# Routed experts on one core: five of six 128-row transposes moved from TensorE to VectorE in 32x32 blocks, and the weighed output to ScalarE

## The chip, the cores and the metric

One Trainium2 chip, one of its cores. The metric is the device time of one execution in microseconds, the median of three runs of the kernel. TensorE (PE), VectorE (DVE), ScalarE (ACT), GpSimd (POOL) and SyncE (SP) run their own instruction streams and wait for each other by semaphores.

## What is computed

A language-model block: adaptive token embedding of 16 x 256 tokens with width 256, a path-attention layer, and a mixture of experts, all in f32. The change touches the last of them only, cut here to what matters:

```python
gate = jnp.einsum('bsd,ed->bse', x, Wg) + routing_bias
_, top_idx = jax.lax.top_k(gate, K)                    # K = 4 of E = 8
...
out = _swiglu(x, Ws1, Ws2, Ws3)                        # shared expert
h1 = jnp.einsum('bsd,ehd->ebsh', x, W1)                # H = 682
h2 = jnp.einsum('bsd,ehd->ebsh', x, W2)
eo = jnp.einsum('ebsh,edh->ebsd', jax.nn.sigmoid(h1) * h1 * h2, W3)
out = out + jnp.einsum('ebsd,bse->bsd', eo, weights)
```

## The kernel before

The kernel runs its stages one after the other: embedding and projections, attention, then routing with the shared expert (`route_and_share`), and last the routed experts (`experts`, line 1896), the stage that the change touches. Routing has written, per expert, lists of token numbers with their weights; the experts' stage goes through them in NTILES = 135 tiles of 128 tokens each, padded per expert. All weights of the eight experts are in SBUF by then (W12, W3).

For one tile n the work is:

- GpSimd gathers 128 rows of the normed input from DRAM into `xs` with an indirect DMA (`gather`, L1962 to L1967). `xs` is one buffer. VectorE has copied the list of rows into `gidx` before (`tokens_in`, L2060).
- TensorE transposes xs in two pieces into the PSUM tile `pX` (`rows_T`, L1996 to L2001), and ScalarE copies it to `xT` (L2106).
- TensorE multiplies xT by the first factor's weights into `pH` and by the second's into `pV` (`up`, L2003 to L2008), each 682 columns in two halves of HH = 341.
- ScalarE takes silu of pH into `sl` (L2111), VectorE multiplies sl by pV into `g`, 128 tokens by 682 features (`hidden_of`, L2070 to L2074).
- TensorE transposes g in NHT = 6 parts of HT = 114 features into `pT` (`hidden_T`, L2010 to L2016). ScalarE copies four parts to `hT` (L2116), VectorE the other two (`features`, L2076 to L2079).
- TensorE multiplies the six parts by W3 into `pD` (`down_of`, L2018 to L2024), VectorE scales pD by each token's weight `wcol` into `y` (`weighed`, L2081 to L2085), and GpSimd adds y to rows of the sum in DRAM with a second indirect DMA, waits for it to land, and only then goes on (`add`, L1969 to L1978). The list of rows `sidx` and the weights `wcol` are two column copies on VectorE (`tokens_out`, L2062 to L2068).

The order on each engine is written out by hand. TensorE's step n (L2029 to L2040) is: up into pH for n, hidden_T(n-1), rows_T(n+1), up into pV for n, down_of(n-1). VectorE's loop is features(n), tokens_in(n+3), hidden_of(n+1), tokens_out(n), weighed(n). ScalarE's is silu_of(n+1), features(n), rows_T(n+2). GpSimd's is gather(n+3), add(n). In tokens_in and tokens_out the number of the tile is read from SBUF into a register (`value_load`), as the list differs from tile to tile. A signal that is waited for with k = 0 is one of the tile before: `wait(dve, n, added, 0)` is passed when add(n-1) has landed.

What follows one after the other through two tiles, then: y(n) is added; when the add has landed, GpSimd issues gather(n+4); TensorE takes those rows up in rows_T(n+4) in its step n+3, behind which it goes on to up into pV and to down_of(n+2).

Of the kernel before, what the change touches and what calls it, by code (L numbers as in the profile page):

```python
# [5 lines left out]
P = 128  # L6
# [3 lines left out]
ALU = mybir.AluOpType  # L10
ACT = mybir.ActivationFunctionType
X = mybir.AxisListType.X
DS = bass.ds

B, T, D = 16, 256, 256
# [16 lines left out]
E1, HF, HT, NHT = 9, 682, 114, 6  # L32
NE, TOPK = 8, 4
NTE = NT
NTILES = TOPK * NT + NE - 1
# [30 lines left out]
def wait(eng, it, signal, k):  # L66

    eng.wait_ge(signal.sem, signal.at(it, k))  # L68
# [634 lines left out]
def attend(nc, sems, loaded, consts, F_d, tm_d, n_d, x_d, h_d, wo, h2_d):  # L703
# [14 lines left out]
    SL = NP2 * NCH  # L718
    HH = 2
    with ExitStack() as ctx:  # L720
# [8 lines left out]
        Fs = sb("Fs", [P, NP2, NG, NA, 2, P])  # L729
        Qb = sb("Qb", [P, NP2, NG, NA, HH, P])  # L730
        Wb = sb("Wb", [P, NP2, NG, NA, 4, HH, CH])
        Fw = sb("Fw", [P, NG, NA, P])
        Fwb = sb("Fwb", [P, NG, NA, 4, HH, CH])
        NPs = sb("NPs", [P, 4, NG, NA, CH])
# [12 lines left out]
        lpA, lpB = sb("lane_prod_A", [P, 2048]), sb("lane_prod_B", [P, 1024])  # L747
        Xb = sb("Xb", [P, NP2, 4, NG, NA, HH, CH])

# [1146 lines left out]
def experts(nc, sems, loaded, consts, before, empty, W12, W3, w_in, tile, expert, xn_d, acc_d, slot_d, out):  # L1896
# [3 lines left out]

    HH = HF // 2
    with ExitStack() as ctx:
        sb, ps = sbufs(nc, ctx), psums(nc, ctx)

# [2 lines left out]
        def sig(name, per=1):  # L1909
            signals.append(Signal(nc, sems, "p5_" + name, per))  # L1910
            return signals[-1]

        slots = sb("slots", [P, NE * NTE + 1, 2])
        ident5 = sb("ident5", [P, P])
        gidx = sb("gidx", [P, 1], I32)
        sidx = sb("sidx", [P, 1], I32)
        wcol = sb("wcol", [P, 1])
# [1 line left out]
        xs = sb("xs", [P, D])  # L1919
        xT = sb("xT5", [P, KC, P])  # L1920
        sl = sb("sl5", [P, 2, HH])
        g = sb("g5", [P, NHT * HT])
        hT = sb("hT5", [HT, NHT, P])
        y = sb("y5", [P, D])

        pH = ps("pH5", [P, 2, 512])
        pV = ps("pV5", [P, 2, 512])
        pT = ps("pT5", [P, 2, 512])
        pX = ps("pX5", [P, 512])
        pD = ps("pD5", [P, 512])  # L1930

        g_in, s_in, w_col = sig("g_in"), sig("s_in"), sig("w_col")
        gathered = Signal(nc, sems, "p5_gathered", 16, first=0)
        adding = Signal(nc, sems, "p5_adding", 16, first=0)
        added = sig("added")
        moved, carried, xt_p, xt, silu, hidden, up_h, down = [signal.onward(rises) for signal, rises in before]
        up_v, ht_p, ht_a, ht_v, scaled = sig("up_v"), sig("ht_p"), sig("ht_a"), sig("ht_v"), sig("scaled")
        done = sig("done")
        block = ctx.enter_context(nc.Block())

# [49 lines left out]
        @block.tensor  # L1990
        def _(pe):
            mm = nc.tensor.matmul
            pe.wait_ge(consts.sem, consts.count(4))
            pe.wait_ge(w_in.sem, w_in.count(16 * 2 * B))

            def rows_T(n):  # L1996
                pe.wait_ge(gathered.sem, n * 16 + 16)
                wait(pe, n, xt, 0)
                for c in range(KC):
                    last = pe.transpose(pX[:, c * P:(c + 1) * P], xs[:, c * P:(c + 1) * P], ident5[:])  # L2000
                last.then_inc(xt_p.sem, 1)  # L2001

            def up(n, e, m, bank, signal):  # L2003
                for i in range(2):
                    for c in range(KC):
                        last = mm(bank[:, i, 0:HH], xT[:, c, :], W12[:, DS(e, 1), c, m, i * HH:(i + 1) * HH].rearrange("p o n -> p (o n)"),  # L2006
                                  start=(c == 0), stop=(c == KC - 1))
                last.then_inc(signal.sem, 1)  # L2008

            def hidden_T(n):  # L2010
                wait(pe, n, hidden, 1)
                wait(pe, n, ht_a, 0)
                wait(pe, n, ht_v, 0)
                for t in range(NHT):
                    last = pe.transpose(pT[0:HT, t // 4, t % 4 * P:(t % 4 + 1) * P], g[:, t * HT:(t + 1) * HT], ident5[:])  # L2015
                last.then_inc(ht_p.sem, 1)  # L2016

            def down_of(n, e):  # L2018
                wait(pe, n, ht_a, 1)
                wait(pe, n, ht_v, 1)  # L2020
                wait(pe, n, scaled, 0)
                for t in range(NHT):
                    last = mm(pD[:, 0:D], hT[:, t, :], W3[:, DS(e, 1), t, :].rearrange("p o n -> p (o n)"), start=(t == 0), stop=(t == NHT - 1))  # L2023
                last.then_inc(down.sem, 1)  # L2024

            def expert_of(n):
                return pe.value_load(expert[0:1, DS(n, 1)], min_val=0, max_val=NE - 1)

            def step(n, last):  # L2029
                e = expert_of(n)  # L2030
                wait(pe, n, xt, 1)
                wait(pe, n, silu, 0)
                up(n, e, 0, pH, up_h)
                if last is not None:
                    e_last = expert_of(last)
                    hidden_T(last)
                rows_T(n + 1)
                up(n, e, 1, pV, up_v)
                if last is not None:
                    down_of(last, e_last)  # L2040

            rows_T(0)
            step(0, None)
            with pe.Fori(0, NTILES - 1) as it:
                step(it + 1, it)
            hidden_T(NTILES - 1)
            down_of(NTILES - 1, expert_of(NTILES - 1))

        @block.vector
        def _(dve):  # L2050
            dve.wait_ge(loaded.sem, loaded.count(16 * 2))
            dve.wait_ge(consts.sem, consts.count(4))
            def tile_of(n):
                return dve.value_load(tile[0:1, DS(n, 1)], min_val=0, max_val=NE * NTE)  # L2054

            def tokens_in(n):

                if not isinstance(n, int) or n > 0:
                    dve.wait_ge(gathered.sem, n * 16)
                dve.tensor_copy(gidx[:], slots[:, DS(tile_of(n), 1), 0]).then_inc(g_in.sem, 1)  # L2060

            def tokens_out(n):  # L2062

                wait(dve, n, added, 0)
                t = tile_of(n)
                dve.tensor_copy(sidx[:], slots[:, DS(t, 1), 0]).then_inc(s_in.sem, 1)  # L2066
                wait(dve, n, scaled, 0)
                dve.tensor_copy(wcol[:], slots[:, DS(t, 1), 1]).then_inc(w_col.sem, 1)  # L2068

            def hidden_of(n):  # L2070
                wait(dve, n, up_v, 1)
                wait(dve, n, silu, 1)
                wait(dve, n, ht_p, 0)
                dve.tensor_tensor(g[:, 0:HF].rearrange("p (i n) -> p i n", i=2), sl[:], pV[:, :, 0:HH], ALU.mult).then_inc(hidden.sem, 1)  # L2074

            def features(n):  # L2076
                wait(dve, n, ht_p, 1)
                wait(dve, n, down, 0)
                dve.tensor_copy(hT[:, 4:NHT, :], pT[0:HT, 1, 0:(NHT - 4) * P].rearrange("p (t n) -> p t n", n=P)).then_inc(ht_v.sem, 1)  # L2079

            def weighed(n):  # L2081
                wait(dve, n, down, 1)
                wait(dve, n, w_col, 1)
                wait(dve, n, added, 0)
                dve.tensor_scalar(y[:], pD[:, 0:D], wcol[:, 0:1], None, ALU.mult).then_inc(scaled.sem, 1)  # L2085

            tokens_in(0)
            tokens_in(1)
            tokens_in(2)
            hidden_of(0)  # L2090
            with dve.Fori(0, NTILES - 1) as it:
                features(it)
                tokens_in(it + 3)
                hidden_of(it + 1)
                tokens_out(it)
                weighed(it)
            tokens_out(NTILES - 1)
            features(NTILES - 1)
            weighed(NTILES - 1)

        @block.scalar
        def _(act):
            def rows_T(n):
                wait(act, n, xt_p, 1)
                wait(act, n, up_v, 0)
                act.activation(xT[:].rearrange("p c n -> p (c n)"), pX[:, 0:D], ACT.Copy).then_inc(xt.sem, 1)  # L2106

            def silu_of(n):
                wait(act, n, up_h, 1)
                wait(act, n, hidden, 0)  # L2110
                act.activation(sl[:], pH[:, :, 0:HH], ACT.Silu).then_inc(silu.sem, 1)  # L2111

            def features(n):
                wait(act, n, ht_p, 1)
                wait(act, n, down, 0)
                act.activation(hT[:, 0:4, :].rearrange("p t n -> p (t n)"), pT[0:HT, 0, :], ACT.Copy).then_inc(ht_a.sem, 1)  # L2116

            load_table(act, True)
            rows_T(0)
            silu_of(0)  # L2120
            rows_T(1)
            with act.Fori(0, NTILES - 1) as it:
                silu_of(it + 1)
                features(it)
                rows_T(it + 2)
            features(NTILES - 1)

# [79 lines left out]
```

## Time and profile before

| | us |
|---|---|
| median of 3 runs | 2870.88 (2862.73 to 2872.56) |
| the profiled execution | 2875.85 |
| its span, first to last instruction | 2874.1 |
| TensorE busy | 2506.1 (87%) |
| VectorE busy | 1364.7 (47%) |
| GpSimd busy | 1186.0 (41%) |
| ScalarE busy | 876.0 (30%) |

The experts' stage runs from about 1745 us of the span to its end. Start times in the rows are in microseconds from the start of the span, durations in microseconds in the timeline and in nanoseconds (mean of one) in the grouped view. PE is TensorE's matmuls, PEld its weight loads; one f32 matmul of the program is two of the profile, so that up has 8 and down 12. The ends of matmuls are modelled.

### The profile page before, as it was taken

The page shows a single profiled execution, that of the slowest core. Times are in us where ns is not written, and L with a number is a line of the kernel's source. Part 1 is how long each engine was busy: PE and PEld are TensorE (multiplying, and loading weights), DVE is VectorE, ACT ScalarE, POOL GpSimd, SP SyncE. Part 2 cuts the span into 40 slices and gives each one's busy share as a digit, 9 for nine tenths or more (in the row PEclk, how much of TensorE's full clock was granted, in tenths as well). Part 3 has the DMA queues.
Part 4 walks back from the last instruction along what each step waited for, and adds up shares of the span by engine and source line. Part 5 has one row for each costly group of instructions (what it writes and reads, how often), then busy time and mean ns, then how long its engine had stood idle before and what let it go on. Part 6 is the DMA issues. An engine that isn't in the chain of part 4 may idle for free. (4 is left out here: it accounts for less than half of the span.)

```text
span 2874.1 us, 83565 instructions
## 1 busy us (share of the span) xinstructions
PE 2506.1 (87%) x28910; PEld 1978.1 (69%) x28911; DVE 1364.7 (47%) x3811; ACT 876.0 (30%) x2092; POOL 1186.0 (41%) x1210
## 2 busy tenths in 40 slices
PE   5878763988888888888599997999999999999996
PEld 3555543777777777777488885777777777777774
DVE  3566556667667667667345553222222222222221
ACT  2455440444434434334222331222222222211221
POOL 4455442454544445445044343333333333333332
PEclk9899885999999999989799998999999999999998
DMA  2343337545455455545433331221112121112123
GB/s 49 103 130 110 101 107 137 105 97 127 95 106 114 104 101 112 117 94 109 120 117 95 111 117 30 33 33 32 32 33 33 33 33 33 32 33 33 33 33 80
DMA packets 435405, 225.99 MB, mean 79 GB/s; under 512 B 284955, under 2 KB 417520, under 8 KB 433090
## 3 DMA queue, kind: packets, MB, share of 16 engines
q1 hardware_dynamic: 399618, 180.35, 25.0%
q0 software_dynamic: 35584, 42.43, 9.6%
q8 instruction: 188, 3.08, 0.5%
q14 instruction: 15, 0.12, 0.0%
HBM read 138.94 MB, written 87.95 MB: 79 GB/s over the span
## 5 line engine op out<-in xcount | busy, mean ns | idle before, releaser
L2023 PE MATMUL pD<-W,hT 114*128 x1620 | 374.7, 381 | 6.3 <-DVE hT L2079 6.3
L2023 PEld LDWEIGHTS pD<-W,hT 114*128 114x128 f32 x1620 | 309.0, 191 | 68.6 <-issue 6.5
L2006 PE MATMUL pH<-W,xT 128*128 x1080 | 334.5, 452 | 1.3 <-ACT xT L2106 1.3
L2006 PE MATMUL pV<-W,xT 128*128 x1080 | 332.2, 450 | 0.0
L1448 ACT ACTIVATE Ps<-pS,nm 128x224 f32<-128x224 f32 (+7 forms) x512 | 167.1, 380 | 473.6 <-DVE nm L1292 473.1
L2111 ACT ACTIVATE sl<-pH 128x682 f32<-128x682 f32 x135 | 100.0, 741 | 617.2 <-PE pH L2006 617.2
L2006 PEld LDWEIGHTS pH<-W,xT 128*128 128x128 f32 x1080 | 205.4, 190 | 89.1 <-issue 3.6
L2006 PEld LDWEIGHTS pV<-W,xT 128*128 128x128 f32 x1080 | 194.5, 190 | 78.7
L1975 POOL DMA_INDIRECT sum_scratch<-y,sidx x135 | 215.0, 1593 | 70.7 <-issue 70.7
L1171 PE MATMUL pS<-KS,Qh 64*64 64x32 f32 (+7 forms) x2048 | 208.4, 310 | 22.9 <-ACT KS L1459 17.8
L2079 DVE COPY hT<-pT 114x256 f32<-114x256 f32 x135 | 57.4, 425 | 342.7 <-PE pT L2015 342.7
L2074 DVE TENSOR_TENSOR g<-sl,pV 128x682 f32<-128x682 f32 x135 | 117.0, 866 | 202.8 <-PE pV L2006 202.8
L1966 POOL TENSOR_TENSOR step<-zero 128x1 f32<-128x1 f32 x137 | 26.7, 195 | 389.9 <-DMA sum_scratch<-y,sidx 374.6
L1688 PE MATMUL pU<-xT,W12s 128*114 128x256 f32 x768 | 171.0, 383 | 0.0
L245 POOL DMA_INDIRECT E<-in_emb,idx x152 | 146.4, 963 | 53.5 <-issue 53.4
L1967 POOL DMA_INDIRECT xs<-xn_scratch,gidx x137 | 136.6, 997 | 69.7 <-issue 68.6
L1171 PEld LDWEIGHTS pS<-KS,Qh 64*64 64x64 f32 x2048 | 128.0, 139 | 53.8 <-issue 47.2
L1173 PE MATMUL pK<-KS,Hb 64*64 64x128 f32 (+6 forms) x1792 | 157.0, 293 | 4.4 <-issue 4.4
L1688 PEld LDWEIGHTS pU<-xT,W12s 128*114 128x114 f32 x768 | 136.5, 180 | 28.3
L1197 PE MATMUL pT<-ident,Ps 128*128 128x128 f32 (+3 forms) x776 | 132.6, 297 | 19.9 <-ACT PT L1480 19.3
L1108 PE MATMUL pA<-Fs,Wb 64*64 64x64 f32 x2096 | 118.3, 237 | 35.1 <-DVE RW L1272 22.6
L2085 DVE TENSOR_SCALAR y<-pD,wcol 128x256 f32<-128x256 f32 x135 | 65.3, 484 | 166.8 <-PE pD L2023 166.8
(274 smaller groups left out, 5205.5 us busy)
## 6 DMA issues: line engine op xcount, KB each, us to landing
heads_scratch<-FT SPq DMA_DIRECT2D x16, 1536.0 KB, 5.1
Fs<-heads_scratch SPq DMA_DIRECT2D x36, 512.0 KB, 5.5
W<-in_w SPq DMA_DIRECT2D x16, 684.0 KB
Fw<-heads_scratch SPq DMA_DIRECT2D x19, 512.0 KB, 5.1
xt_scratch<-NPs SPq DMA_DIRECT2D x72, 128.0 KB, 2.8
lane_M<-xt_scratch SPq DMA_DIRECT2D x18, 512.0 KB, 5.2
Qb<-heads_scratch SPq DMA_DIRECT2D x72, 128.0 KB, 4.8
Wb<-heads_scratch SPq DMA_DIRECT2D x72, 128.0 KB, 4.5
```

Of the source, the lines that this page charges most:

```text
L245: pool.indirect_dma_start(out=E[:, a, EO[i]:EO[i] + EW[i]], out_offset=None, in_=emb[i], in_offset=bass.IndirectOffsetOnAxis(ap=idx[:, a, ...
L1108: last = mm(gkq[pair(i), g, :].rearrange("p (b m t) -> p b m t", b=2, m=2), Wb[pair(i), n % 2, g, a, q, :, :], Fs[pair(i), n % 2, g, a, :, ...
L1171: mm(pS[pair(1 - i), b, g % 2, 0:w], Qh[pair(i), e % 2, g, :, :], KS[pair(i), e % 2, g, 0:w], start=(g % 2 == 0), stop=False)
L1173: mm(pK[pair(i), b, g % 2, 0:w], Hb[pair(i), e % 2, g, :, :], KS[pair(i), e % 2, g, 0:w], start=(g % 2 == 0), stop=False)
L1197: last = pe.transpose(pT[0:w, g, :], Ps[:, e % 2, g, P * second:P * second + w], ident3[:])
L1448: last = act.activation(Ps[:, e % 2, g, 0:CH * (c + 1)], pS[:, b, g % 2, 0:CH * (c + 1)], ACT.Exp, bias=nm[:, e % 2, g:g + 1])
L1688: last = mm(pU[0:HT, t % 4, m, :], W12s[:, c, m, t * HT:(t + 1) * HT], xT[:, c, :], start=(c == 0), stop=(c == KC - 1))
L1967: pool.indirect_dma_start(out=xs[:], out_offset=None, in_=xn_d, in_offset=bass.IndirectOffsetOnAxis(ap=gidx[:], axis=0)).then_inc(gathered ...
L1975: pool.indirect_dma_start(out=acc_d, out_offset=bass.IndirectOffsetOnAxis(ap=sidx[:], axis=0), in_=y[:], in_offset=None, compute_op=ALU.ad ...
L2006: last = mm(bank[:, i, 0:HH], xT[:, c, :], W12[:, DS(e, 1), c, m, i * HH:(i + 1) * HH].rearrange("p o n -> p (o n)"), start=(c == 0), stop ...
L2023: last = mm(pD[:, 0:D], hT[:, t, :], W3[:, DS(e, 1), t, :].rearrange("p o n -> p (o n)"), start=(t == 0), stop=(t == NHT - 1))
L2074: dve.tensor_tensor(g[:, 0:HF].rearrange("p (i n) -> p i n", i=2), sl[:], pV[:, :, 0:HH], ALU.mult).then_inc(hidden.sem, 1)
```

## The change

- **Transposes.** TensorE transposes only the last of the six parts (`last_part`, behind down_of of the tile before). The first NV = 5 are transposed by VectorE (`turn`): for each quarter q of 32 tokens and each quarter j of a part's 128 columns, one instruction transposes five blocks of 32x32 from g[32q:, 0:5, 32j:] to hT[32j:, b, 0:5, 32q:], 16 instructions in all. So that the blocks fit, g has rows of 128 columns for each part (114 of them used), and hT has 128 partitions. hT becomes double (b), so the loops go by two tiles.
- **Order on VectorE.** tokens_in(n+3), hidden_of(n+1), the first eight transposes of n+1, tokens_out(n), the other eight.
- **ScalarE.** It copies only the one part, and computes y from pD with wcol as scale (`weighed`). Its loop is silu_of(n+1), rows_T(n+2), weighed(n), last_part(n+1).
- **HH** becomes NHT * HT // 2 = 342, so that a half has three whole parts.
- **GpSimd** and its order stay as they are.

```diff
-    HH = HF // 2
+    HH = NHT * HT // 2
+    QR = P // 32
+    NV = NHT - 1
...
-        g = sb("g5", [P, NHT * HT])
-        hT = sb("hT5", [HT, NHT, P])
+        g = sb("g5", [P, NHT, P])
+        hT = sb("hT5", [P, 2, NHT, P])
...
-            def hidden_T(n):
+            def last_part(n):
                 wait(pe, n, hidden, 1)
                 wait(pe, n, ht_a, 0)
-                wait(pe, n, ht_v, 0)
-                for t in range(NHT):
-                    last = pe.transpose(pT[0:HT, t // 4, t % 4 * P:(t % 4 + 1) * P], g[:, t * HT:(t + 1) * HT], ident5[:])
-                last.then_inc(ht_p.sem, 1)
+                pe.transpose(pT[0:HT, 0:P], g[:, NV, 0:HT], ident5[:]).then_inc(ht_p.sem, 1)
-
-            def down_of(n, e):
+
+            def down_of(n, e, b):
                 wait(pe, n, ht_a, 1)
-                wait(pe, n, ht_v, 1)
+                wait(pe, n, turned, 1)
                 wait(pe, n, scaled, 0)
                 for t in range(NHT):
-                    last = mm(pD[:, 0:D], hT[:, t, :], W3[:, DS(e, 1), t, :].rearrange("p o n -> p (o n)"), start=(t == 0), stop=(t == NHT - 1))
+                    last = mm(pD[:, 0:D], hT[0:HT, b, t, :], W3[:, DS(e, 1), t, :].rearrange("p o n -> p (o n)"), start=(t == 0), stop=(t == NHT - 1))
...
-            def step(n, last):
+            def step(n, last, b):
+
                 e = expert_of(n)
                 wait(pe, n, xt, 1)
                 wait(pe, n, silu, 0)
                 up(n, e, 0, pH, up_h)
-                if last is not None:
-                    e_last = expert_of(last)
-                    hidden_T(last)
                 rows_T(n + 1)
+                wait(pe, n, hidden, 0)
                 up(n, e, 1, pV, up_v)
                 if last is not None:
-                    down_of(last, e_last)
+                    down_of(last, expert_of(last), b)
+                last_part(n)
...
-                wait(dve, n, down, 1)
-                wait(dve, n, w_col, 1)
-                wait(dve, n, added, 0)
-                dve.tensor_scalar(y[:], pD[:, 0:D], wcol[:, 0:1], None, ALU.mult).then_inc(scaled.sem, 1)
...
+            def turn(n, b, quarters, free):
+
+                wait(dve, n, hidden, 1)
+                if free:
+                    wait(dve, n - 1, down, 0)
+                for q in quarters:
+                    for j in range(QR):
+                        last = dve.transpose(hT[32 * j:32 * (j + 1), b, 0:NV, 32 * q:32 * (q + 1)], g[32 * q:32 * (q + 1), 0:NV, 32 * j:32 * (j + 1)])
+                if quarters[-1] == QR - 1:
+                    last.then_inc(turned.sem, 1)
...
-            with dve.Fori(0, NTILES - 1) as it:
-                features(it)
-                tokens_in(it + 3)
-                hidden_of(it + 1)
-                tokens_out(it)
-                weighed(it)
+            turn(0, 0, range(QR), False)
+            with dve.Fori(0, (NTILES - 1) // 2) as it:
+                for b in range(2):
+                    n = it * 2 + b
+                    tokens_in(n + 3)
+                    hidden_of(n + 1)
+                    turn(n + 1, 1 - b, range(2), True)
+                    tokens_out(n)
+                    turn(n + 1, 1 - b, range(2, QR), True)
             tokens_out(NTILES - 1)
-            features(NTILES - 1)
-            weighed(NTILES - 1)
...
-            def features(n):
+            def last_part(n, b, free):
                 wait(act, n, ht_p, 1)
-                wait(act, n, down, 0)
-                act.activation(hT[:, 0:4, :].rearrange("p t n -> p (t n)"), pT[0:HT, 0, :], ACT.Copy).then_inc(ht_a.sem, 1)
+                if free:
+                    wait(act, n - 1, down, 0)
+                act.activation(hT[0:HT, b, NV, :], pT[0:HT, 0:P], ACT.Copy).then_inc(ht_a.sem, 1)
+
+            def weighed(n):
+                wait(act, n, down, 1)
+                wait(act, n, w_col, 1)
+                wait(act, n, added, 0)
+                act.activation(y[:], pD[:, 0:D], ACT.Copy, scale=wcol[:, 0:1]).then_inc(scaled.sem, 1)
...
-            with act.Fori(0, NTILES - 1) as it:
-                silu_of(it + 1)
-                features(it)
-                rows_T(it + 2)
-            features(NTILES - 1)
+            last_part(0, 0, False)
+            with act.Fori(0, (NTILES - 1) // 2) as it:
+                for b in range(2):
+                    n = it * 2 + b
+                    silu_of(n + 1)
+                    rows_T(n + 2)
+                    weighed(n)
+                    last_part(n + 1, 1 - b, True)
+            weighed(NTILES - 1)
```

## Rows read from the trace of the kernel before

**Rows 1.** The page: the span, and TensorE's granted clock in 40 slices.
```profile
span 2874.1 us, 83565 instructions
...
PEclk9899885999999999989799998999999999999998
```

**Rows 2.** The chain in order of time, 2300 to 2317: start, length, what.
```profile
2301.51 2.30 PE pH L2006 x8
2303.81 0.65 PE pT L2015 x6
...
2304.68 2.30 PE pV L2006 x8
2306.98 2.59 PE pD L2023 x12
```

**Rows 3.** Timeline, 2300 to 2317: start, length, engine, line, operation, [idle before <-releaser].
```profile
2301.55 0.48 DVE L2085 TENSOR_SCALAR y<-pD,wcol 128x256 f32<-128x256 f32 x1 [1.21 <-PE pD L2023]
2302.33 0.19 POOL L1974 TENSOR_TENSOR step<-zero 128x1 f32<-128x1 f32 x1 [1.32 <-DVE y L2085]
2303.04 1.59 POOL L1975 DMA_INDIRECT sum_scratch<-y,sidx  x1 [0.51 <-issue]
...
2304.59 0.42 DVE L2079 COPY hT<-pT 114x256 f32<-114x256 f32 x1 [2.55 <-PE pT L2015]
2305.53 0.15 DVE L2060 CAST gidx<-slots 128x1 int32 x1 [0.52 <-issue]
...
2307.01 0.38 ACT L2106 ACTIVATE xT<-pX 128x256 f32<-128x256 f32 x1 [1.84 <-PE pV L2006]
2307.17 0.87 DVE L2074 TENSOR_TENSOR g<-sl,pV 128x682 f32<-128x682 f32 x1 [1.49 <-PE pV L2006]
2307.43 0.19 POOL L1966 TENSOR_TENSOR step<-zero 128x1 f32<-128x1 f32 x1 [2.80 <-DMA sum_scratch<-y,sidx]
2308.09 0.15 DVE L2066 CAST sidx<-slots 128x1 int32 x1
2308.11 1.00 POOL L1967 DMA_INDIRECT xs<-xn_scratch,gidx  x1 [0.49 <-issue]
2308.24 0.15 DVE L2068 COPY wcol<-slots 128x1 f32 x1
...
2309.61 0.48 DVE L2085 TENSOR_SCALAR y<-pD,wcol 128x256 f32<-128x256 f32 x1 [1.22 <-PE pD L2023]
...
2312.25 0.25 PEld L2000 LDWEIGHTS pX<-ident,xs 128*128 128x128 f32 x2
```

**Rows 4.** Timeline, 1748 to 1753: the first gather, and TensorE's first use of it.
```profile
1748.73 1.02 POOL L1967 DMA_INDIRECT xs<-xn_scratch,gidx  x1 [0.51 <-POOL step L1966]
1751.75 0.29 PEld L2000 LDWEIGHTS pX<-ident,xs 128*128 128x128 f32 x2 [19.74 <-issue]
```

**Rows 5.** DMA issues: out<-in, engine, operation, count, median us to landing.
```profile
xs<-xn_scratch,gidx POOLq DMA_INDIRECT x137, 2.8
```

**Rows 6.** Groups by line and shape, VectorE: count | busy us, mean ns | idle.
```profile
L1272 DVE STREAM_TRANSPOSE RW<-Wb 128x256 f32<-128x256 f32 x131 | 56.9, 435 | 0.0
```

**Rows 7.** Timeline of VectorE in the attention stage, 1032 to 1034.
```profile
1032.64 0.44 DVE L1272 STREAM_TRANSPOSE RW<-Wb 128x256 f32<-128x256 f32 x1
1032.99 0.39 DVE L1286 TENSOR_TENSOR Qh<-pB,Qb 128x256 f32<-128x256 f32 x1
```

**Rows 8.** Groups by line and shape, ScalarE: an exponential whose bias is a column.
```profile
L1448 ACT ACTIVATE Ps<-pS,nm 128x256 f32<-128x256 f32 x64 | 26.7, 471 | 43.8 <-DVE nm L1292 43.8
```

**Rows 9.** Timeline of the last two tiles, 2840 to 2875.
```profile
2841.37 0.48 DVE L2085 TENSOR_SCALAR y<-pD,wcol 128x256 f32<-128x256 f32 x1 [1.21 <-PE pD L2023]
...
2847.38 0.15 DVE L2066 CAST sidx<-slots 128x1 int32 x1 [5.53 <-POOLq L1978]
...
2848.28 5.48 PE L2023 MATMUL pD<-W,hT 114*128 x12 [6.30 <-DVE hT L2079]
2853.81 0.48 DVE L2085 TENSOR_SCALAR y<-pD,wcol 128x256 f32<-128x256 f32 x1 [5.75 <-PE pD L2023]
```

More of the change, by code:

```diff
@@ L1927, in experts @@
         pV = ps("pV5", [P, 2, 512])
-        pT = ps("pT5", [P, 2, 512])
+        pT = ps("pT5", [P, 512])
         pX = ps("pX5", [P, 512])
@@ L1936, in experts @@
         moved, carried, xt_p, xt, silu, hidden, up_h, down = [signal.onward(rises) for signal, rises in before]
-        up_v, ht_p, ht_a, ht_v, scaled = sig("up_v"), sig("ht_p"), sig("ht_a"), sig("ht_v"), sig("scaled")
+        up_v, turned, scaled = sig("up_v"), sig("turned"), sig("scaled")
+        ht_p, ht_a = sig("ht_p"), sig("ht_a")
         done = sig("done")
@@ L2033, in step @@
                 up(n, e, 0, pH, up_h)
-                if last is not None:
-                    e_last = expert_of(last)
-                    hidden_T(last)
                 rows_T(n + 1)
+                wait(pe, n, hidden, 0)
                 up(n, e, 1, pV, up_v)
                 if last is not None:
-                    down_of(last, e_last)
+                    down_of(last, expert_of(last), b)
+                last_part(n)
             rows_T(0)
[L2043 to L2047, printed above, removed]
+            step(0, None, 0)
+            with pe.Fori(0, (NTILES - 1) // 2) as it:
+                for b in range(2):
+                    step(it * 2 + (b + 1), it * 2 + b, b)
+            down_of(NTILES - 1, expert_of(NTILES - 1), 0)
         @block.vector
@@ L2072, in hidden_of @@
                 wait(dve, n, silu, 1)
+                wait(dve, n, turned, 0)
                 wait(dve, n, ht_p, 0)
-                dve.tensor_tensor(g[:, 0:HF].rearrange("p (i n) -> p i n", i=2), sl[:], pV[:, :, 0:HH], ALU.mult).then_inc(hidden.sem, 1)
-            def features(n):
[L2077 to L2081, printed above, removed]
-                wait(dve, n, down, 1)
-                wait(dve, n, w_col, 1)
-                wait(dve, n, added, 0)
-                dve.tensor_scalar(y[:], pD[:, 0:D], wcol[:, 0:1], None, ALU.mult).then_inc(scaled.sem, 1)
+                dve.tensor_tensor(g[:, :, 0:HT].rearrange("p (i t) n -> p i t n", i=2), sl[:].rearrange("p i (t n) -> p i t n", n=HT),
+                                  pV[:, :, 0:HH].rearrange("p i (t n) -> p i t n", n=HT), ALU.mult).then_inc(hidden.sem, 1)
+            def turn(n, b, quarters, free):
[7 more added lines that the diff above has]
+                    last.then_inc(turned.sem, 1)
             tokens_in(0)
@@ L2111, in silu_of @@
                 act.activation(sl[:], pH[:, :, 0:HH], ACT.Silu).then_inc(silu.sem, 1)
-            def features(n):
+            def last_part(n, b, free):
                 wait(act, n, ht_p, 1)
-                wait(act, n, down, 0)
-                act.activation(hT[:, 0:4, :].rearrange("p t n -> p (t n)"), pT[0:HT, 0, :], ACT.Copy).then_inc(ht_a.sem, 1)
+                if free:
[6 more added lines that the diff above has]
+                act.activation(y[:], pD[:, 0:D], ACT.Copy, scale=wcol[:, 0:1]).then_inc(scaled.sem, 1)
             load_table(act, True)
@@ L2121, in _ @@
             rows_T(1)
-            with act.Fori(0, NTILES - 1) as it:
-                silu_of(it + 1)
-                features(it)
-                rows_T(it + 2)
-            features(NTILES - 1)
+            last_part(0, 0, False)
+            with act.Fori(0, (NTILES - 1) // 2) as it:
+                for b in range(2):
+                    n = it * 2 + b
[4 more added lines that the diff above has]
+            weighed(NTILES - 1)
 def mixture(nc, sems, loaded, consts, h2_d, t, out):
```

## The prediction, made before the changed kernel was run

> **What bounds the kernel now.** I read the page first: the execution's span, and the granted clock in slices [rows 1]. The routed experts are the last two fifths of it, at nine or ten tenths of the clock. Then the chain of work in two slots of that loop: it never leaves TensorE [rows 2]. One slot is 2.30 (up, first half) + 0.65 (six transposes of the product) + 0.22 to the next piece (two transposes of the rows) + 2.30 (up, second half) + 2.59 (down) = 8.06 us, 8.055 below; two y products in a row start 8.06 us apart [rows 3]. So TensorE bounds the loop, but the next question is which loop is second, and by how little. That is in the timeline of one slot [rows 3]. The rows xs of a tile stand in one buffer, and GpSimd gathers tile n+4 only after it has added y of tile n to DRAM. Follow it: y(n) ends 2302.03; GpSimd's step starts 2302.33, the add is issued at 2303.04, its landing lets the next step go at 2307.43, and the gather of n+4 is issued at 2308.11, 6.08 us after y. From the issue of a gather to the first weight load that uses it took 3.02 us where TensorE had nothing else to wait for [rows 4] (2.8 us to landing by the DMA view [rows 5]). That makes 2311.13 or so, and TensorE takes those rows up at 2312.25 [rows 3]. **The gather loop has 1.1 us of slack in two slots (16.11 us)**: from rows_T(n+4) TensorE goes on in the same step to down(n+2), so y(n) leads to y(n+2).
>
> **The change part by part.**
> Five of six transposes leave TensorE: 5 x 0.65/6 = 0.54 us a slot, all on the chain [rows 2]. One is left, behind the down product. TensorE's own floor becomes 8.055 - 0.54 = 7.51 us a slot. HH is 342 and no longer 341 columns, which is nothing beside it.
>
> VectorE gets 16 transposes a slot, each 32 partitions by 5 x 32 = 160 columns. It loses the copy of two parts (0.42) and y (0.48) [rows 3]. The trace has transposes of 128 partitions by 256 columns at 435 ns [rows 6]; one column costs 154 ns in the wcol copy [rows 3]. The straight line through both has 1.10 ns a column and gives 0.33 us for 160. That is the time of one alone. The next instruction may start before it ends: after the transpose at 1032.64 the next one starts 0.35 later, though it lasted 0.44 [rows 7]. Scaled by the same slope that is 0.245 us for each. So the price of one lies between 0.245 (overlapped) and 0.365 (its duration and the 0.03 to 0.05 us that an instruction waiting for the one before it shows, as sidx after g, [rows 3]). I take 0.33, duration after duration: the rows that overlap all begin at partition 0 on both sides, while here each transpose writes another group of 32 partitions than the one ahead of it, and no row shows such a pair overlapping. The sum of the 16 is 5.28 us; with g 0.87 and three index copies at 0.15 VectorE has 6.6 us of work in a slot. It fits under 7.51, so VectorE isn't the bound. The whole product is turned at 0.19 + 0.87 + 0.05 + 5.28 + 0.30 = 6.7 us after up ends, before down wants it at one slot after that end.
>
> The Trainium skill (VectorE: DVE Perf Modes, section Two Vector instructions with no wait between them) says that a Vector instruction whose output or input starts in another quadrant of partitions than the last one's starts only when all earlier ones have finished. By that rule the overlapped price would be out, and the sum below would stay at +20 us or above. No row of this trace has such a pair. The same page, in Rules for kernel authors, wants a 128x128 transpose on TensorE where PSUM will do as its destination, which speaks against the change; the rows here have 0.11 us on TensorE against 3.9 to 5.8 us for five on VectorE, but on an engine with idle time.
>
> **tokens_out moves.** Before, sidx and wcol follow directly behind g: wcol is written by 2308.39, and y waits only for down, which ends at 2309.57 [rows 2, 3]. After, tokens_out(n) stands behind the first eight transposes of n+1, and y(n), now on ScalarE, waits for wcol(n). In time after the end of up (2306.98): g starts at 0.19, ends 1.06, + 0.05, + 8 x 0.33 = 2.64, + 0.15 + 0.15 = 4.05 (down has ended at 2.59). ScalarE starts within 0.04 of its releaser (xT at 2307.01). Its copy of 128x256 from PSUM is 0.38 us [rows 3], and 0.47 where the instruction has a column operand, in an exponential [rows 8]; y has the column wcol as its scale, so 0.47 and not 0.38. That GpSimd sees ScalarE's end as soon as it saw VectorE's (0.30) is assumed. y ends at 4.56; before it ended at 3.11 (2310.09). **y is 1.45 us later**, against 1.1 us of slack.
> The value load of tokens_out costs some 0.9 us on the sequencer: gidx comes 0.94 after the start of the copy ahead of it, sidx 0.92 after the start of g, whether that instruction lasts 0.42 or 0.87 [rows 3]. So the sequencer runs ahead, and the transposes in the queue cover it. If they did not, it would be 0.9 - 0.33 = 0.6 us more.
> Also hidden by this: what ScalarE has after y (one part of 128 columns, less than 0.38 us) is done at 4.9, before its next silu at about 5.0. add(n-1) must have landed before sidx(n): y(n-1) ends at 4.56 - 8.23 = -3.67, and 5.4 us on is 1.7, before 3.75. The waits of turn for down(n-2) and of TensorE for hidden are long met: the one transpose comes 1.5 us after g ends. tokens_in(n+4), first in the slot, has its copy done by about 7, and the gather that wants it starts three us on.
>
> **The sum.** Two slots become 16.11 - 1.10 + 1.45 = 16.46 us, 8.23 each, against the floor of 15.02. Even and odd tiles are chained apart, so slots may alternate at 7.5 and 8.9. From y(0) to y(133): 66 x 16.46 + 7.51 = 1093.9, before 133 x 8.055 = 1071.3: +22.6. At the start y(0) is 1.45 later, and the first up of tile 1 waits for g(0) and its transpose, some 0.5: +2.0. At the end before, y(134) came 12.44 us after y(133), as the copy of two parts stood behind tokens_out, which waited for the add, and down ran 5.48 us at the lower clock after 6.3 us of idleness [rows 9]. After, down(134) starts when all is turned, 2.1 us after y(133) (6.69 - 4.56), takes 5.5 again and y 0.5, 8.1 in all; wcol would be there at 5.53 + 0.3 [rows 9]. -4.3. Sum +20.3 us. The profiled execution took 2875.85 us (span 2874.1), 5 above the median of 2870.88, so I put 2870.88 + 20 = 2891 us.
>
> **Rivals.**
> A. The transposes overlap (0.245 each). For: an independent pair in the trace does so [rows 7]. Against: none changes its partitions. Then y ends at 0.19 + 0.87 + 0.05 + 1.96 + 0.3 + 0.04 + 0.47 = 3.88, 0.77 late, two slots 15.78: 66 x 15.78 + 7.51 - 1071.3 = -22.3, + 1.3 at the start, - 5 at the end: -26, 2845 us. This is the other side; it decides where 8 transposes cost under 2.3 us (0.29 each), as 1.45 - 2.64 + 2.3 = 1.1. The Trainium skill's rule above speaks against it.
> B. The gather loop is shorter than I put it (by 1.4 us in two slots), and TensorE's floor of 7.51 holds: 133 x 0.545 = 72.5, and 4.5 at the ends: -77, 2794 us. For: landings are 2.8 and not 3.02. Against: that is 0.2, and the rest are intervals read in the steady state.
> C. The value load shows, or the change of partitions costs the hand-over too (0.365): two slots 16.74 to 17.1, +40 to +60, 2910 to 2930 us.
> D. It does nothing that can be measured: TensorE gives up its 0.54 us a slot and waits it away again. That takes two slots of 16.1, as with a landing 0.2 earlier and 0.31 us a transpose (16.46 - 0.2 - 0.16): within 8 us of 2871.
> Should GpSimd issue its DMAs more slowly beside the transposes, that would add to C; no row read here bears on it.
>
> **Chances.** Forecast 0.42, A 0.20, B 0.12, C 0.14, D 0.12. From these: faster by over 0.3% 0.33, within 0.3% (what a measurement of this kernel can tell from no change) 0.12, slower 0.55. The range goes from A's 2845, less 4 for its error, to C's 2930; B is left out, and what lies above C. The likeliest case alone, 0.32 to 0.35 a transpose with the landing 0.2 either way, would be 2880 to 2908.
>
> **What would show it.** Right: the waits of TensorE name the gather (pX L2000 after xs) with 0.5 to 0.9 us a slot, uneven from slot to slot; wcol starts 3.6 to 4 us after up's end; y is ACTIVATE at 0.47; starts of transposes lie 0.33 apart. Wrong: starts 0.25 apart (A), no idle time of TensorE (B), a gap ahead of sidx (C), a lower granted clock in the loop, or TensorE waiting for the last VectorE transpose in place of the gather. The forecast is wrong as a whole if the price of a change of partitions, which no row shows, is not the duration of one transpose.

## The result, and the profile after

The changed kernel took 2894.4 us (median of 20 runs), the kernel before 2866.6 in its 20; the ratio is 1.0093, 95% interval 1.0077 to 1.0109. It is slower, by 0.9%. The profiled execution has a span of 2899.9 us against 2874.1 [rows 1]. The page's lines for it: the span, busy times of TensorE and VectorE, the granted clock in slices, the chain by engine, and the two new groups.

```profile
span 2899.9 us, 83837 instructions
...
PE 2463.3 (85%) x28235; PEld 1884.0 (65%) x28236; DVE 1953.3 (67%) x5701; ACT 894.0 (31%) x2227; POOL 1182.5 (41%) x1210
...
PEclk8998885999989999999799998999999999999998
...
DMA 15%; PE 8%; DVE 7%; issue 6%; DVEq 2%; ACT 1%; POOL 1%; POOLq 1%; ACTq 0%
...
L2089 DVE STREAM_TRANSPOSE hT<-g 32x160 f32<-32x160 f32 x2160 | 725.7, 336 | 46.8
...
L2130 ACT ACTIVATE y<-pD,wcol 128x256 f32<-128x256 f32 x135 | 64.0, 474 | 533.9 <-DVE wcol L2072 526.4
```

The chain that ended last was 38% TensorE on the page before; now DMA has the largest share, and nearly all of it is the two indirect DMAs. TensorE is busy for 43 us less and the program is 26 us longer. The waits of 1800 to 2830 us say for what (who waited for whom: us in total, times, longest):

```profile
ACT y L2130 <- DVE wcol L2072: 487.1, 124, 4.0
POOL step L1973 <- DMA sum_scratch<-y,sidx: 350.7, 124, 3.0
...
PEld pX L2007 <- DMA xs<-xn_scratch,gidx: 120.2, 115, 3.1
PE pX L2007 <- DMA xs<-xn_scratch,gidx: 64.7, 81, 2.5
```

y waits for wcol where it waited for down, and TensorE waits for the gather, 65 us over 124 slots or 0.52 each. Before, TensorE waited for no gather there. One turn of the loop, from the timeline (start, length, engine, line, operation, idle before; it answers to [rows 3]):

```profile
2304.06 0.87 DVE L2079 TENSOR_TENSOR g<-sl,pV 128x684 f32<-128x684 f32 x1 [1.19 <-PE pV L2013]
2305.05 2.78 DVE L2089 STREAM_TRANSPOSE hT<-g 32x160 f32<-32x160 f32 x8
...
2306.60 0.99 POOL L1974 DMA_INDIRECT xs<-xn_scratch,gidx  x1 [0.49 <-issue]
2307.84 0.15 DVE L2070 CAST sidx<-slots 128x1 int32 x1
2307.91 0.14 DVE L2072 COPY wcol<-slots 128x1 f32 x1
...
2308.14 0.47 ACT L2130 ACTIVATE y<-pD,wcol 128x256 f32<-128x256 f32 x1 [3.88 <-DVE wcol L2072]
...
2308.91 0.19 POOL L1981 TENSOR_TENSOR step<-zero 128x1 f32<-128x1 f32 x1 [1.32 <-ACT y L2130]
...
2309.37 0.20 PEld L2007 LDWEIGHTS pX<-ident,xs 128*128 128x128 f32 x2 [0.96 <-DMA xs<-xn_scratch,gidx]
...
2309.61 1.59 POOL L1982 DMA_INDIRECT sum_scratch<-y,sidx  x1 [0.51 <-issue]
...
2314.69 0.99 POOL L1974 DMA_INDIRECT xs<-xn_scratch,gidx  x1 [0.48 <-issue]
```

wcol comes 3.85 us after the start of g (before: 1.07 [rows 3]); y ends at 2308.61, and the gather that it lets go is issued 6.08 us later, the same distance as before. From the issue of the gather at 2306.60 to TensorE's weight load it is 2.77 us.

Where the 25.8 us of span went, by the starts of y in the timelines of both (y(0), y(133), y(134)):

| stretch | before | after | difference | predicted |
|---|---|---|---|---|
| start to the stage's first weight load | 1751.75 | 1748.12 | -3.6 | 0 |
| from there to y(0) | 18.1 | 21.3 | +3.2 | +2.0 |
| y(0) to y(133) | 1071.5 | 1101.9 | +30.4 | +22.6 |
| y(133) to y(134) | 12.4 | 8.1 | -4.3 | -4.3 |
| y(134) to the end | 20.3 | 20.4 | +0.1 | 0 |

The first row is the stages ahead, which the change doesn't touch. One slot is 1101.9 / 133 = 8.285 us, before 8.057. That is a mean of unlike slots. Starts of y elsewhere in the loop:

```profile
1999.93 0.47 ACT L2130 ACTIVATE y<-pD,wcol 128x256 f32<-128x256 f32 x1 [3.97 <-DVE wcol L2072]
2007.46 0.47 ACT L2130 ACTIVATE y<-pD,wcol 128x256 f32<-128x256 f32 x1 [3.88 <-DVE wcol L2072]
2016.51 0.47 ACT L2130 ACTIVATE y<-pD,wcol 128x256 f32<-128x256 f32 x1 [3.97 <-DVE wcol L2072]
2023.95 0.47 ACT L2130 ACTIVATE y<-pD,wcol 128x256 f32<-128x256 f32 x1 [3.88 <-DVE wcol L2072]
```

Slots of 7.53, 9.05 and 7.44 us: a short and a long one take turns. Over all 133 slots the median of the first of each pair is 7.53 us and that of the second 8.97. Only in some stretches, the one at 2304 among them, are they nearer to each other (7.8 to 8.8). Before the change all but one of the 133 were 8.05 or 8.06.

The last two rows of the table are seen in the tail's timeline:

```profile
2874.32 5.14 PE L2027 MATMUL pD<-W,hT 114*128 x12 [4.54 <-DVE hT L2089]
...
2879.50 0.47 ACT L2130 ACTIVATE y<-pD,wcol 128x256 f32<-128x256 f32 x1 [7.48 <-PE pD L2027]
```

### The profile page after: what moved, and what is told of

Read it like the earlier page. It is cut to its first block and busy times, and to the rows that moved or that the text cites. A ratio compares the mean times of both kernels' runs of the same rounds, so it can differ in the third digit from the quotient of the medians.

```text
span 2899.9 us, 83837 instructions
## 1 busy us (share of the span) xinstructions
PE 2463.3 (85%) x28235; PEld 1884.0 (65%) x28236; DVE 1953.3 (67%) x5701; ACT 894.0 (31%) x2227; POOL 1182.5 (41%) x1210
## 5 line engine op out<-in xcount | busy, mean ns | idle before, releaser
L2089 DVE STREAM_TRANSPOSE hT<-g 32x160 f32<-32x160 f32 x2160 | 725.7, 336 | 46.8
L2013 PE MATMUL pH<-W,xT 128*128 x1080 | 341.9, 459 | 1.5 <-issue 0.9
L2013 PEld LDWEIGHTS pH<-W,xT 128*128 128x128 f32 x1080 | 195.2, 191 | 102.1 <-issue 17.9
L2079 DVE TENSOR_TENSOR g<-sl,pV 128x684 f32<-128x684 f32 x135 | 117.2, 868 | 171.4 <-PE pV L2013 171.4
L2130 ACT ACTIVATE y<-pD,wcol 128x256 f32<-128x256 f32 x135 | 64.0, 474 | 533.9 <-DVE wcol L2072 526.4
L2113 ACT ACTIVATE xT<-pX 128x256 f32<-128x256 f32 x136 | 52.2, 384 | 334.2 <-PE pV L2013 326.8
L1292 DVE TENSOR_REDUCE nm<-pS 128x2 f32<-128x64 f32 (+7 forms) x256 | 111.1, 446 | 58.3 <-PE pS L1182 58.0
```

What stands on the lines that cost most here:

```text
L2079: dve.tensor_tensor(g[:, :, 0:HT].rearrange("p (i t) n -> p i t n", i=2), sl[:].rearrange("p i (t n) -> p i t n", n=HT), pV[:, :, 0:HH].re ...
L2089: last = dve.transpose(hT[32 * j:32 * (j + 1), b, 0:NV, 32 * q:32 * (q + 1)], g[32 * q:32 * (q + 1), 0:NV, 32 * j:32 * (j + 1)])
```

## The experiments

The theory: y(n) waits for wcol(n), which stands behind eight transposes; y(n) opens the loop of add, landing, gather, rows_T, up, g, eight transposes, wcol and y(n+2), and this loop, not TensorE or VectorE, sets the time. The main rivals: VectorE's transposes as a whole are too slow for down, or ScalarE is the wrong place for y. A second question is why a transpose costs 0.35 us and not 0.24. The slot of each run is (start of y(133) - start of y(0)) / 133 in its timeline.

| run | kernel changed | y(0), y(133) us | slot us | ratio to before (95%) |
|---|---|---|---|---|
| before | | 1769.83, 2841.37 | 8.057 | 1 |
| after | | 1769.43, 2871.38 | 8.285 | 1.0093 (1.0077 to 1.0109) |
| e1 | before | 1763.53, 2835.05 | 8.057 | 0.9978 (0.9953 to 1.0004) |
| e2 | after | 1763.33, 2779.51 | 7.640 | 0.9811 (0.9763 to 0.9860) |
| e3 | after | 1776.57, 3006.26 | 9.246 | 1.0598 (1.0551 to 1.0645) |
| e4 | after | 1757.95, 2768.28 | 7.596 | 0.9787 (0.9736 to 0.9838) |
| e5 | after | 1766.00, 2802.52 | 7.793 | 0.9878 (0.9834 to 0.9921) |
| e6 | after | 1766.69, 2786.64 | 7.669 | 0.9852 (0.9817 to 0.9887) |
| e7 | before | 1761.39, 2832.88 | 8.056 | 1.0004 (0.9970 to 1.0039) |
| e8 | after | 1761.66, 2772.45 | 7.600 | 0.9829 (0.9790 to 0.9869) |
| e9 | e4 | 1785.52, 2796.00 | 7.598 | 0.9791 (0.9768 to 0.9814) |
| e10 | e8 | 1763.05, 2773.77 | 7.599 | 0.9770 (0.9742 to 0.9797) |

### e1: y on ScalarE alone

```diff
@@ VectorE's loop
                 tokens_out(it)
-                weighed(it)
@@ ScalarE's loop
                 rows_T(it + 2)
+                weighed(it)
...
-                dve.tensor_scalar(y[:], pD[:, 0:D], wcol[:, 0:1], None, ALU.mult).then_inc(scaled.sem, 1)
+                act.activation(y[:], pD[:, 0:D], ACT.Copy, scale=wcol[:, 0:1]).then_inc(scaled.sem, 1)
```

> The kernel before with one part of the change: y = pD * wcol on ScalarE in place of VectorE, all else as it was. My theory (the late wcol lengthens the gather loop, the engine of y does not): y still starts when down ends and lasts 0.47 in place of 0.48 us, TensorE stays the bound at 8.06 us a slot, ratio to the kernel before 1.000 within 0.003. Rival (ScalarE's y is what makes y late, by its hand-over to GpSimd or by standing behind ScalarE's other work): 1.005 to 1.01.

Ratio 0.9978, interval up to 1.0004, and a slot of 8.057 us as before. The slack of this kernel could hide a y that is a little late, so the parts of the loop matter more than the ratio: from the end of y to the gather it is 6.14 us on average in both, and y ends 0.07 us later behind wcol than before. So y on ScalarE costs 0.07 us of lateness here, and as the cause of the lost time this rival is out.

### e2 and e3: the index copies behind 4 or 12 transposes in place of 8

```diff
-                    turn(n + 1, 1 - b, range(2), True)
+                    turn(n + 1, 1 - b, range(1), True)
                     tokens_out(n)
-                    turn(n + 1, 1 - b, range(2, QR), True)
+                    turn(n + 1, 1 - b, range(1, QR), True)
```

(e2; e3 has range(3) and range(3, QR).)

> The changed kernel with tokens_out behind 4 transposes of the slot in place of 8; the other 12 follow. My theory (y(n) waits for wcol(n), and y(n) opens the loop over add and gather to y(n+2)): wcol and y come 4 x 0.35 = 1.4 us earlier, two slots go from 16.58 to 15.2 us, 7.6 each, 66 x 1.4 = 92 us less: ratio to the kernel before about 0.977 (2800 us). Rival (VectorE's 16 transposes themselves are too slow, down waits for the turned product): nothing changes, 1.009.

> The changed kernel with tokens_out behind 12 transposes in place of 8. My theory: wcol and y come 1.4 us later, two slots 17.98 us, 92 us more than the changed kernel: ratio to the kernel before about 1.041 (2985 us). Rival (the 16 transposes as a whole set the time): 1.009, as their number and the end of the last are the same.

The same 16 transposes, in the same slot, ended by the same signal: only the place of two copies of one column each moved, and the program went from 1.009 to 0.981 or to 1.060. That rules out the 16 transposes as the bound. e2's timeline:

```profile
2302.32 0.87 DVE L2079 TENSOR_TENSOR g<-sl,pV 128x684 f32<-128x684 f32 x1 [0.46 <-PE pV L2013]
...
2304.78 0.14 DVE L2072 COPY wcol<-slots 128x1 f32 x1
...
2305.01 0.47 ACT L2130 ACTIVATE y<-pD,wcol 128x256 f32<-128x256 f32 x1 [2.49 <-DVE wcol L2072]
```

wcol is at 2.46 us behind the start of g (2302.32), 1.39 earlier than in the changed kernel, and a slot lost 0.645 us where 0.70 was expected. e3 went the other way by 0.96 us where 0.70 was expected. The rest has a second cause, in its timeline:

```profile
2302.13 0.20 PEld L2007 LDWEIGHTS pX<-ident,xs 128*128 128x128 f32 x2 [3.03 <-DMA xs<-xn_scratch,gidx]
...
2302.40 3.97 PE L2013 MATMUL pV<-W,xT 128*128 x8
```

Behind a wait of 3 us the second half of up took 3.97 us, where it takes 2.47 at the full clock. Two windows of e3 show the clock in this place and over the loop. They give stretch, length, busy time of each engine, granted clock, DMA share and GB/s:

```profile
2304.00:2305.00 1.00, 1.00 (x3) 0.56 (x2) 0.00 (x0) 0.00 (x0) 0.00 (x0) 0.50 0.86 116
...
2400.00:2700.00 300.00, 263.18 (x1005) 183.19 (x1004) 213.69 (x648) 52.91 (x128) 95.13 (x129) 0.96 0.17 28
```

In the first the granted clock is 0.50, the lower of the two levels (1.2 and not 2.4 GHz). Over three stretches of 300 us from 1800 us on it is 0.97, 0.97 and 0.96; the changed kernel has 1.00, 0.99 and 1.00. So a long wait is paid for once more in the work behind it, 1.5 us in these rows, and the loop closes over that work. Of the 128 second halves of up that the timeline shows whole, 22 take over 3 us in e3, one in the changed kernel.

### e4 and e7: the gather issued ahead of the wait for the add

```diff
-            with pool.Fori(0, NTILES - 1) as it:
-                gather(it + 3)
-                add(it)
-            add(NTILES - 1)
+            gather(3)
+            add(0)
+            with pool.Fori(0, NTILES - 2) as it:
+                gather(it + 4)
+                landed(it)
+                add(it + 1)
+            landed(NTILES - 2)
+            add(NTILES - 1)
+            landed(NTILES - 1)
```

(landed holds the last two lines of add: the wait for adding, and the rise of added.)

> The changed kernel, VectorE's order untouched; GpSimd issues gather(n+4) before it waits for the landing of add(n), and tells of the landing after it. My theory: the gather is issued some 2.7 us earlier after y, the loop has slack again and TensorE's own 7.51 us a slot is what is left: 133 x (8.29 - 7.51) = 104 us less than the changed kernel, ratio to the kernel before about 0.973 (2790 us), though wcol is as late as before. Rival (the late wcol or the transposes hurt in another way, through scaled, pD or the turned product): 1.009.

> The kernel before with GpSimd's order of e4 (gather(n+4) issued ahead of the wait for the landing of add(n)). My theory: the gather loop had 1.1 us of slack in two slots there and TensorE was the bound, so nothing is gained: ratio 1.000 within 0.003. Rival (the order of GpSimd costs time in either kernel): 0.99 or less.

In e4 wcol is as late as in the changed kernel, and the time is gone all the same. Its timeline:

```profile
2304.73 0.14 DVE L2079 COPY wcol<-slots 128x1 f32 x1
...
2304.99 0.47 ACT L2137 ACTIVATE y<-pD,wcol 128x256 f32<-128x256 f32 x1 [3.97 <-DVE wcol L2079]
...
2308.80 0.99 POOL L1974 DMA_INDIRECT xs<-xn_scratch,gidx  x1 [0.49 <-issue]
...
2312.85 0.42 PEld L2014 LDWEIGHTS pX<-ident,xs 128*128 128x128 f32 x2
```

The gather goes 3.34 us after the end of y in place of 6.08, and TensorE takes the rows up 4.05 us after it, without a wait. The ratio is 0.9787. The same edit in the kernel before (e7) gives 1.0004: there the loop had slack, and TensorE was the bound. Together the two runs show the loop as the cause: it costs where the change made y late, and nothing where it did not. Of the expected 0.973, e4 falls short by a slot of 7.596 us in place of 7.51, below.

### e6 and e8: the copies first, and both edits

```diff
-                    turn(n + 1, 1 - b, range(2), True)
                     tokens_out(n)
-                    turn(n + 1, 1 - b, range(2, QR), True)
+                    turn(n + 1, 1 - b, range(QR), True)
```

(e6; e8 is e2's and e4's edits together.)

> The changed kernel with tokens_out directly behind g, ahead of all 16 transposes. y then waits only for down, as before the change. But sidx waits for the landing of add(n-1) and for a value load of 0.9 us, and all 16 transposes stand behind it. My theory: gather loop 15.0 us in two slots, no bound any more; VectorE is next, 0.19 + 1.5 + 0.2 + 16 x 0.35 + 0.1 = 7.5 to 7.8 us a slot: ratio 0.975 to 0.985, no better than behind one quarter. Rival (sidx has to be late for the landing, so that VectorE stalls): above 1.

> The changed kernel with both edits, tokens_out behind one quarter and the gather issued ahead of the landing. My theory: either edit frees the loop down to about TensorE's floor of 7.51 us a slot, so together they give no more than the gather's edit alone: ratio 0.973, two slots 15.0 to 15.1. Rival (each removes a cost of its own): 0.94 to 0.95.

e6 has 7.669 us a slot, between the 7.5 and 7.8 expected, and is no better than e2. In two slots in a row its sidx looks like this:

```profile
2300.63 0.87 DVE L2079 TENSOR_TENSOR g<-sl,pV 128x684 f32<-128x684 f32 x1 [0.53 <-PE pV L2013]
...
2301.55 0.15 DVE L2070 CAST sidx<-slots 128x1 int32 x1
...
2308.12 0.87 DVE L2079 TENSOR_TENSOR g<-sl,pV 128x684 f32<-128x684 f32 x1 [0.54 <-PE pV L2013]
2309.05 0.19 POOL L1973 TENSOR_TENSOR step<-zero 128x1 f32<-128x1 f32 x1 [2.82 <-DMA sum_scratch<-y,sidx]
2309.32 0.15 DVE L2070 CAST sidx<-slots 128x1 int32 x1 [0.33 <-issue]
```

In the first, sidx starts 0.92 us after the start of g, as before the change, and without idle time: g covers the value load. In the second there are 0.33 us of idle time. They are not the value load, which is the same there, though the profile puts them down to issue. They fit the wait for the landing of add(n-1): that landing lets GpSimd's step go at 2309.05, and sidx starts 0.27 us behind it. In all 61 slots of this kind between tiles 4 and 129, sidx starts 0.27 to 0.29 us behind that step. So the rival named for e6 came true in small: VectorE stalls for the landing in every second slot.

e8 has e4's slot (7.600), so the edits remove one and the same cost. Its ratio of 0.983 is above e4's 0.979, but the intervals overlap; by the slots they are equal.

### e5, e11 and e12: what one transpose costs

```diff
-  last = dve.transpose(hT[32 * j:32 * (j + 1), b, 0:NV, 32 * q:32 * (q + 1)], g[32 * q:32 * (q + 1), 0:NV, 32 * j:32 * (j + 1)])
+  last = dve.transpose(hS[:, b, j, :, 32 * q:32 * (q + 1)], g[0:32, 0:NV, 32 * j:32 * (j + 1)])                  # e5
+  last = dve.transpose(hS[:, b, j, :, 32 * q:32 * (q + 1)], g[32 * q:32 * (q + 1), 0:NV, 32 * j:32 * (j + 1)])   # e11, q inner
+  last = dve.transpose(hT[32 * j:32 * (j + 1), b, 0:NV, 32 * q:32 * (q + 1)], g[0:32, 0:NV, 32 * j:32 * (j + 1)]) # e12
```

(hS is a tile of 32 partitions, which nothing reads; hT is set to zero once in e5 and e11. In all three the output isn't the product.)

> The changed kernel with all 16 transposes reading partitions 0 to 31 of g and writing partitions 0 to 31 of a scratch tile, in the same shape (32 x 160) and number; down reads a hT that is set to zero once, so the product of the transposes is left out of the output. If it is the change of partition group that keeps a transpose from starting before the one ahead has ended: starts 0.25 us apart in place of 0.35, 8 of them 0.8 us less, two slots 15.8 us, ratio to the kernel before about 0.991. Rival (transposes of 160 columns are 0.35 apart whatever their partitions): 1.009.

> As e5 (all 16 transposes write partitions 0 to 31 of a scratch tile, down reads a constant hT, so their product is left out of the output), but each reads another group of 32 partitions of g than the one ahead. If a change on the reading side alone holds the next transpose back: starts 0.35 us apart, as in the changed kernel. If only the writing side counts: 0.24, as in e5.

> The changed kernel with all transposes reading partitions 0 to 31 of g (the output is then not the product), while each still writes another group of 32 partitions of hT than the one ahead. If a change on the writing side alone holds it back: starts 0.35 us apart and the changed kernel's time, ratio 1.009. If only the reading side counts: 0.24 and e5's 0.988.

Eight transposes in a row in e5's timeline:

```profile
2300.59 1.92 DVE L2091 STREAM_TRANSPOSE hS<-g 32x160 f32<-32x160 f32 x8
```

In that of e11, where the reads move:

```profile
2306.31 2.76 DVE L2091 STREAM_TRANSPOSE hS<-g 32x160 f32<-32x160 f32 x8
```

In that of e12, where the writes move:

```profile
2301.63 2.78 DVE L2089 STREAM_TRANSPOSE hT<-g 32x160 f32<-32x160 f32 x8
```

With one transpose at 0.295 us in e5 and 0.33 in the others (their groups by shape), starts are (1.92 - 0.295) / 7 = 0.23 us apart in e5, and 0.35 in e11 and e12, as in the changed kernel ((2.78 - 0.336) / 7). A transpose that reads and writes the partitions of the one ahead starts before that has ended; one that moves on either side starts only after. Either side is enough. e5's ratio is 0.988 (0.991 expected). e11 and e12 have the changed kernel's time, 1.0105 (1.0031 to 1.018) and 1.0122 (1.0095 to 1.015).

### e9 and e10: the register load of the expert

```diff
                 up(n, e, 0, pH, up_h)
+                e_last = None if last is None else expert_of(last)
                 rows_T(n + 1)
...
-                    down_of(last, expert_of(last), b)
+                    down_of(last, e_last, b)
```

> e4 (gather issued ahead of the landing) with the register load of the last tile's expert moved on TensorE from right ahead of down to behind the first half of up, where the kernel before has it. e4's slots alternate between 7.44 and 7.75 us, and in the longer one TensorE's weight loads show 0.3 us of idle time put down to issue, ahead of down. My theory: that is this load, which the sequencer can't finish while the second half of up runs; moved, slots are 7.5 us throughout, some 10 us less than e4, ratio to the kernel before about 0.975. Rival (the idle time is that of the loop's branch, or no bound at all): as e4, 0.979.

> e8 (tokens_out behind one quarter, gather ahead of the landing) with the same moved register load. My theory: y has slack in e4 already, so this one equals e9 within 0.003, ratio about 0.975. Rival (the early wcol is worth something of its own): below e9 by over 0.003.

e4 should have come down to 7.51 us a slot. Its slots are 7.44 and 7.75 in turn, and in the longer one the chain's pieces are longer (start, length, what), against 2.59 and 2.30 in the other:

```profile
2308.12 2.63 PE pD L2034 x12
2310.75 0.11 PE pT L2027
2310.86 2.43 PE pH L2020 x8
```

The guess was the register load. It was wrong: e9's slot is 7.598, and the idle time is where it was:

```profile
2305.11 2.46 PEld L2034 LDWEIGHTS pD<-W,hT 114*128 114x128 f32 x12 [0.32 <-issue]
```

By the pieces above this gap is also the smaller part of the loss: of the 0.17 us that two slots of e4 take above 2 x 7.51, down has 0.04 and the first half of up 0.13 (its weight loads have a gap of their own, 12 us in 62 slots). In e4 and e9 the gap ahead of down comes in one slot of two; in e6, with the same loop, in 102 of about 124. So it doesn't simply go with one place in the doubled loop body. What both gaps are stays open; no run tells the loop's branch from other causes.

e10 has the same slot of 7.599. With 0.977 (0.9742 to 0.9797) it has the lowest ratio, 2.3% ahead of the kernel before and 3.2% ahead of the changed one (0.977 / 1.0093 = 0.968), but the intervals of e4, e9 and e10 overlap, and their slots can't be told apart.

## Why the prediction was right, and where its terms were off

**The bound.** Right: TensorE bound the loop before, with a gather loop close behind. e7 shows the first, e4 against the changed kernel the second. The slack of 1.1 us was put a little low: from the gather's issue to the weight load it took 2.77 us in the turn shown, 2.83 on average, and not 3.02, the one number that came from the stage's first tile. The DMA view's 2.8 was the better row, and with it the slack is 1.25 to 1.4 us. This was the largest single error of the sum, 0.19 us too much in each two slots on average.

**The price of a transpose.** Between 0.245 and 0.365 I took 0.33. Alone one lasts 0.336, and starts are 0.35 apart; eight cost 2.79 and not 2.64 us, 0.15 us too small in each two slots. The reason given (no row shows a pair that changes its partitions) has now been shown by e5, e11 and e12 as the cause. The Trainium skill's rule (VectorE: DVE Perf Modes, section Two Vector instructions with no wait between them), that such an instruction starts only when the earlier ones have finished, agrees with these three runs on both sides.

**The lateness of y.** Forecast 4.56 us after the end of up; measured, that end being 0.03 ahead of ScalarE's xT at 2303.88, 2308.61 - 2303.85 = 4.76. The difference is the transposes (+0.15), g to the first of them 0.12 in place of 0.05, wcol to y 0.09 in place of 0.04, against which the two index copies start 0.07 apart and cost 0.21 and not 0.30. wcol started 4.06 us after the end of up, just outside the 3.6 to 4 named as the sign. y itself was 0.474 us, as the row with a column operand had it, and the 6.08 us from there to the gather held in this turn; on average it was 6.15, and 6.14 before the change.

**The sum.** Two slots 16.57 us against 16.46, from y(0) to y(133) +30.4 against +22.6. The pieces of the loop, as means over tiles 4 to 129 from the timelines:

| piece of two slots, us | forecast | before | after |
|---|---|---|---|
| end of y(n) to gather(n+4) | 6.08 | 6.14 | 6.15 |
| gather to TensorE's weight load | 3.02 | 4.08 | 2.83 |
| weight load to g | 2.98 | 2.98 | 3.04 |
| g to the end of y(n+2) | 4.37 | 2.92 | 4.57 |

Two errors, y's lateness put 0.20 too low and the gather's landing 0.19 too high, cancelled, and that was luck. What is left of the miss is 0.07 in the first row, where one turn of the old loop was read and not its mean, and 0.06 in the third, which grew with the change; why it grew stays open. At the start +3.2 against +2.0: the wait for g(0) and its transpose put TensorE back, and up of tile 1 then ran in part at the lower clock, which I had not priced, 3.83 us against 2.56 before. Against that the first half of up of tile 0 took 4.14 us in place of 4.91, as the full clock came back earlier in it.

```profile
1758.27 3.83 PE L2013 MATMUL pH<-W,xT 128*128 x8 [0.94 <-issue]
```

The end was -4.3 as forecast, again with two errors that cancelled: down(134) started 2.47 us after y(133) and not 2.1, and took 5.14 us and not 5.5. Together +20 against a measured +27.8 between the medians (2866.6 to 2894.4); 2891 came so near 2894 also because the three runs of before stood 4 us above the median of its 20.

**What was covered.** The value load of tokens_out was hidden by the transposes, as said. VectorE was no bound, and down did not wait for the turned product within the loop. Slots were said to alternate at 7.5 and 8.9, as even and odd tiles are chained apart; the medians are 7.53 and 8.97, with stretches between where both are 7.8 to 8.8.

**The rivals.** A (overlap) would have happened without the change of partitions: e5's slot is 7.793, where A said 7.89. B (the loop shorter than counted) is what e4 makes, but the floor under it is 7.60 and not 7.51. Of C, the hand-over came true in small, 0.013 us on top of each transpose, and the value load did not show. D, no difference, missed by 0.23 us a slot (8.285 against 8.057). The Trainium skill's rule that a 128x128 transpose belongs on TensorE where PSUM will do (VectorE: DVE Perf Modes, Rules for kernel authors) spoke against the change. With the same order on GpSimd, e4 with five parts on VectorE has 0.9787 and e7 with all on TensorE 1.0004; in this kernel, where TensorE is the bound and VectorE has time, the measurement decides against the rule.

## What to carry to other kernels

Ahead of taking work off the bounding engine, follow the loops that cross several tiles (one buffer, a DMA that has to land) and write down each one's slack; a copy of one column, 0.15 us long, behind 2.8 us of other work in place of 1.4 turned a gain of 2% into a loss of 1%. When small instructions feed such a loop, place them by when their reader needs them, and let a queue issue the next load ahead of waiting for the last store. Price a series of VectorE instructions that step through partition groups at their full durations, end to end.

## What the runs showed of the hardware that was not expected

- Moving on the reading side alone (e11) or the writing side alone (e12) each holds VectorE's next transpose back, 0.35 against 0.23 us between starts.
- A transpose of 32x160 lasts 0.336 us in the changed kernel and 0.295 in e5.
- Two index copies that take their place from a register, behind queued transposes, start 0.07 us apart; directly behind g it was 0.15 [rows 3].
- In e3 a wait of 3 us on TensorE was followed by a granted clock of 0.50 and by eight matmuls of up that took 3.97 us together, against 2.47 at the full clock.
- In the loop over two tiles, TensorE's weight loads have 0.3 us of idle time put down to issue ahead of down, in one slot of two in e4 and e9, wherever the register load stands.
